# A chunked delta-rule recurrence: outputs and state taken from v and the old state through products of the inverse, instead of through u

## The edit

The output and the state are no longer reached through u. With T scaled by -0.01, and with v's sign turned by its own scale (-1 in place of 0.01), the kernel forms two products for each chunk, B = T'A (128 columns) and G = T'K (64 columns), 192 columns in one matmul (`outputs_and_keys`). Then it forms Q' = Q + K B and K' = K G, 256 columns in one matmul, with the sum Q folded in by one further pass (`through_keys`). With them y = Q' S + B v, and S = S + K' S + G v (`s_and_y`), both straight from v and the state.

The high and low parts of T, of u and of K' (`tT`, `u`, `kp`) give way to those of T, of the products and of Q' and K' (`inv`, `bg`, `qg`). A and K lie side by side in one buffer (`ak`) so that one operand holds both.

```diff
-            def tk(p):
+            def outputs_and_keys(p):
                 pe.wait_ge(t_lo, p.nth(1, 1))
+                pe.wait_ge(at_lo, p.nth(1, 1))
+                if not (isinstance(p.pair, int) and p.off < 1):
+                    pe.wait_ge(y_add, p.nth(J, 0))
+                rows = blocks(p.par)
+                for j in range(J):
+                    last = split_mm(y_ps[:, j * 3 * DS:(j + 1) * 3 * DS], cut(inv, ALL, j),
+                                    (rows[:, j, ATK_HI], rows[:, j, ATK_LO]), True, True)
+                last.then_inc(bg_mm, 1)
+
+            def through_keys(p):
+                pe.wait_ge(bg_lo, p.nth(1, 1))
...
+                def add(out_, lhsT, rhs, start=False):
+                    return nc.tensor.matmul(out_, lhsT, rhs, start=start, stop=False, skip_group_check=True)
+
+                add(b_ps[:, 0:J * C].rearrange("p (j q) -> p j q", j=J), fold, kqT[:, :, KQT_Q[p.par]], start=True)
+                places = b_ps.rearrange("p (k j q) -> p k j q", k=2, j=J)
+                rows = ak[p.par]
                 for j in range(J):
-                    rows = kn[p.par][:, j]
-                    last = split_mm(b_ps[:, j * C:(j + 1) * C], (rows[:, 0:2 * DS], rows[:, 2 * DS:4 * DS]),
-                                    cut(tT, ALL, j), True, True)
-                last.then_inc(kp_mm, 1)
+                    hi, lo = rows[:, j, 7 * DS:9 * DS], rows[:, j, 5 * DS:7 * DS]
+                    whole, part = (m[:, j].rearrange("p (k q) -> p k q", k=2) for m in bg)
+                    add(places[:, :, j], lo, whole)
+                    add(places[:, :, j], hi, whole)
+                    last = add(places[:, :, j], hi, part)
+                last.then_inc(qg_mm, 1)
 
-            def u_and_qs(p, j):
-                if j == 0:
-                    pe.wait_ge(kp_lo, p.nth(1, 1))
-                    pe.wait_ge(v_lo, p.nth(J, 2))
...
-                split_mm(u_ps, cut(tT, ALL, j), cut(v[p.par], ALL, j), True, False)
-                mm(u_ps, kp[:, j], s_hi[p.par], False, False)
-                mm(u_ps, kp[:, j], s_lo[p.par], False, True).then_inc(u_mm, 1)
-
             def s_and_y(p, j):
-                pe.wait_ge(u_lo, p.nth(J, j + 1))
-                mm(y_ps, kqT[:, j, KQT_Q[p.par]], s_hi[p.par], True, False)
-                mm(y_ps, kqT[:, j, KQT_Q[p.par]], s_lo[p.par], False, False)
-                rows = kn[p.par][:, j]
-                for w, m in ((0, 0), (1, 0), (0, 1)):
-                    last = nc.tensor.matmul(s_ps[p.par], rows[:, 2 * w * DS:2 * (w + 1) * DS], u[m], ...)
-                last.then_inc(s_mm, 1)
-                pe.wait_ge(at_lo, p.nth(1, 1))
-                split_mm(y_ps, cut(at[p.par], ALL, j), u, False, True).then_inc(y_mm, 1)
+                if j == 0:
+                    pe.wait_ge(qg_lo, p.nth(1, 1))
+                    pe.wait_ge(v_lo, p.nth(J, 2))
...
+                mm(y_ps, qg[:, 0, j], s_hi[p.par], True, False)
+                mm(y_ps, qg[:, 0, j], s_lo[p.par], False, False)
+                hi, lo = cut(v[p.par], ALL, j)
+                if j == 0 or more(p):
+                    add(qg[:, 1, j], s_hi[p.par])
+                    add(qg[:, 1, j], s_lo[p.par])
+                    add(bg[1][:, j, C:2 * C], hi)
+                    add(bg[0][:, j, C:2 * C], hi)
+                    add(bg[0][:, j, C:2 * C], lo).then_inc(s_mm, 1)
+                split_mm(y_ps, (bg[0][:, j, 0:C], bg[1][:, j, 0:C]), (hi, lo), False, True).then_inc(y_mm, 1)
```

The order of TensorE's step:

```diff
                     kq_transposes(t, 1)
+                if prev:
+                    outputs_and_keys(p)
+                if main:
                     v_half(t, 1, 1)
-                if prev:
-                    tk(p)
-                if main:
                     products(t)
                     k_half(t, 0, 0)
                 if prev:
-                    u_and_qs(p, 0)
+                    through_keys(p)
...
                     double_blocks(t, 2)
                 if prev:
-                    u_and_qs(p, 1)
+                    s_and_y(p, 1)
                 if main:
                     couple_blocks(t, 3)
                     r_half(t, 0, 0)
-                if prev:
-                    s_and_y(p, 1)
-                if main:
                     double_blocks(t, 3)
```

```diff
-            def kp_high(p):
-                copy(kp, b_ps[:, 0:J * C].rearrange("p (j q) -> p j q", j=J), scale=-LR).then_inc(kp_hi, 1)
-            def u_high(p, j):
-                copy(u[0], u_ps).then_inc(u_hi, 1)
+            def bg_high(p):
...
+                copy(own[:, :, 0:C], made[:, :, 0:C])
+                for k in range(2):
+                    last = copy(own[:, :, C + k * DS:C + (k + 1) * DS], made[:, :, C:C + DS])
+            def qg_high(p):
+                copy(qg, b_ps.rearrange("p (k j q) -> p k j q", k=2, j=J)).then_inc(qg_hi, 1)
+            def bg_low(p):
...
+                rest(lo[:, :, 0:C], made[:, :, 0:C], hi[:, :, 0:C])
+                rest(pairs[0], made[:, :, C:C + DS].unsqueeze(2).to_broadcast([P, J, 2, DS]), pairs[1]).then_inc(bg_lo, 1)
+            def qg_low(p):
+                rest(qg[low], b_ps[low].rearrange("p (k j q) -> p k j q", k=2, j=J), qg[low]).then_inc(qg_lo, 1)
```

More of the change, by code:

```diff
@@ L134, in build @@
         kq32 = sb("kq32", [P, J, KQ])
-        kn = [sb(f"kn{i}", [P, J, 5 * DS], F32R) for i in range(2)]
+        ak = [sb(f"ak{i}", [P, J, 9 * DS], F32R) for i in range(2)]
+        AT_HI, AT_LO = slice(0, 3, 2), slice(1, 4, 2)
+        ATK_HI, ATK_LO = slice(0, 5, 2), slice(1, 6, 2)
+        K_HI, K_LO, K_LO2, K_HI2 = 4, 5, slice(5, 7), slice(7, 9)
+        K_HILO, K_LOHI = slice(4, 6), slice(6, 8)
         qn = sb("qn", [P, J, 2 * DS], F32R)
@@ L145, in build @@
         at32 = kq32
-        at = [halves(f"at{i}", [P, J, C]) for i in range(2)]
         z = sb("z", [P, LEVELS + 1, C])
@@ L151, in build @@
         ox, lastT = turn[:, 0], turn[:, 1]
-        tT = halves("tT", [P, J, C])
-        kp = sb("kp", [P, J, C], F32R)
+        inv = halves("inv", [P, J, C])
+        bg = halves("bg", [P, J, 2 * C])
+        qg = sb("qg", [P, 2, J, C], F32R)
+        fold = sb("fold", [P, P], F32R)
         act32 = sb("act32", [P, CC, TT])
@@ L161, in build @@
         s_lo = [sb(f"s_lo{i}", [P, D], F32R) for i in range(2)]
-        u = halves("u", [P, D])
         x_res = sb("x_res", [P, 2, J, D])
@@ L167, in build @@
         s_ps = [pb(f"s_ps{i}") for i in range(2)]
-        u_ps = pb("u_ps")
-        y_ps = u_ps
+        y_ps = pb("y_ps")
         x_ps = pb("x_ps")
@@ L250, in build @@
         t_lo = sem("t_lo")
-        kp_mm = sem("kp_mm")
-        kp_hi = sem("kp_hi")
-        kp_lo = sem("kp_lo")
+        bg_mm = sem("bg_mm")
+        bg_hi = sem("bg_hi")
+        bg_lo = sem("bg_lo")
+        qg_mm = sem("qg_mm")
+        qg_hi = sem("qg_hi")
+        qg_lo = sem("qg_lo")
+        fold_done = sem("fold_done")
         v_mm = sem("v_mm")
@@ L269, in build @@
         g_silu = sem("g_silu")
-        u_mm = sem("u_mm")
-        u_hi = sem("u_hi")
-        u_lo = sem("u_lo")
         s_mm = sem("s_mm")
@@ L303, in xt_bank, with more, blocks @@
             return bank(n + -1, f"xt{1 - j if swapped else j}")
+        def more(p):
+            return not (isinstance(p.pair, int) and p.off == NT - 1)
+        def blocks(par):
+            return ak[par].rearrange("p j (b e) -> p j b e", e=DS)
         block = ctx.enter_context(nc.Block())
@@ L360, in _ @@
             nc.gpsimd.memset(strict, 1.0).then_inc(const0, 1)
-            for k, value in enumerate((EPS, LR, -0.5, 1.0)):
+            for k, value in enumerate((EPS, -1.0, -0.5, 1.0)):
                 nc.gpsimd.memset(small[:, k], value)
@@ L367, in norm_scalars @@
                 mean, var = mv[:, :, 0], mv[:, :, 1]
-                eps, lr, power, one = (small[:, k] for k in range(4))
+                eps, minus, power, one = (small[:, k] for k in range(4))
                 pool.wait_ge(mv_done, n.nth(1, 1))
@@ L385, in norm_scalars @@
                 pool.wait_ge(st_step, n.nth(steps, 5))
-                nc.gpsimd.tensor_tensor(st[:, 3], st[:, 2], lr, ALU.mult).then_inc(st_done, 1)
+                nc.gpsimd.tensor_tensor(st[:, 3], st[:, 2], minus, ALU.mult).then_inc(st_done, 1)
             def xn_low(n):
@@ L406, in at_low @@
                 pool.wait_ge(at_hi, t.nth(1, 1))
-                nc.gpsimd.tensor_tensor(at[t.par][1], at32, at[t.par][0].bitcast(F32),
-                                        ALU.subtract).then_inc(at_lo, 1)
+                rows = blocks(t.par)
+                nc.gpsimd.tensor_tensor(rows[:, :, AT_LO], at32.rearrange("p j (b e) -> p j b e", e=DS),
+                                        rows[:, :, AT_HI].bitcast(F32), ALU.subtract).then_inc(at_lo, 1)
             def act_low(t, m):
@@ L583, in at_high @@
                 act.wait_ge(at_ev, t.nth(1, 1))
-                copy(at[t.par][0], at32).then_inc(at_hi, 1)
```

(122 more changed lines are left out.)

## The program it belongs to

```python
def step(W, qkv):                      # one row; W is B x 512 x 64
    q_t, k_t, v_t = qkv
    y_t = jnp.einsum('bds,bs->bd', W, q_t)
    pred = jnp.einsum('bds,bs->bd', W, k_t)
    W = W - 0.01 * (pred - v_t)[:, :, None] * k_t[:, None, :]
    return (W, y_t)
...
xn = _layernorm(x)
s = xn + ys                            # keys, values, queries: projections of a scaled layer norm of xn
g = _silu(sigmoid(xr @ W_r.T) * (relu(xk @ W_k.T)**2 @ W_v.T))
return x + s * g                       # xr, xk mix each row of xn with the row before
```

## Where the time went without the edit

| what | value |
| --- | --- |
| median of 3 runs | 1216.38 us (1214.83 to 1218.26) |
| the profiled execution: its time, its span | 1215.19 us, 1213.2 us |
| PE (TensorE matmul) busy | 1185.6 us, 98% |
| PEld (weight load) busy | 1034.8 us, 85% |
| DVE (VectorE) busy | 932.7 us, 77% |
| ACT (ScalarE) busy | 686.2 us, 57% |
| POOL (GpSimd) busy | 584.5 us, 48% |
| chain of work that ended last | PE 97%, DVE 2% |
| granted TensorE clock, mean | 0.993 of full |

### One profiled run, no edit

The page is one execution under the profiler, slowest core; times in us unless marked ns, Lnnn a source line. Parts: engine busy times, 40 slices in busy tenths (PEclk is TensorE's granted clock), DMA queues, the critical chain, the costliest instruction groups (busy, mean ns, idle before and its releaser), DMA issues.

```text
span 1213.2 us, 21445 instructions
## 1 busy us (share of the span) xinstructions
PE 1185.6 (98%) x6994; PEld 1034.8 (85%) x6994; DVE 932.7 (77%) x1859; ACT 686.2 (57%) x1436; POOL 584.5 (48%) x629
## 2 busy tenths in 40 slices
PE   6899999999999999999999999999999999999995
PEld 5788888888888888888888888888888888888884
DVE  8777887777887777887777887777877777877752
ACT  7655555655556655556655556655556655556541
POOL 3654544553545453545454545554445544445531
PEclk9999999999999999999999999999999999999997
DMA  5111110111110111110111110111110111111000
GB/s 193 36 52 45 52 45 31 38 43 52 44 51 20 50 43 52 43 52 17 52 43 52 43 52 17 52 43 52 43 52 17 52 43 52 43 52 35 23 21 27
DMA packets 29796, 55.39 MB, mean 46 GB/s; under 512 B 2384, under 2 KB 3024, under 8 KB 29776
## 3 DMA queue, kind: packets, MB, share of 16 engines
q1 hardware_dynamic: 28800, 54.53, 12.5%
q10 hardware_dynamic: 976, 0.60, 0.2%
HBM read 38.35 MB, written 16.78 MB: 45 GB/s over the span
## 4 chain that ended last, share of the span: by engine, by line
PE 97%; DVE 2%; ACT 0%; issue 0%; POOL 0%; POOLq 0%; DVEq 0%
PE f_ps L1113 62%; PE u_ps L1113 13%; PE a_ps L1113 5%; PE s_ps L1326 4%; PE x_ps L1287 3%; PE f_ps L1147 2%; PE a_ps L1282 2%; PE b_ps L1113 2%; PE b_ps L1254 1%; PE a_ps L1254 1%; PE b_ps L1294 1%; PE f_ps L1167 1%; PE x_ps L1270 1%; DVE act L852 0%; DVE bn L812 0%
## 5 line engine op out<-in xcount | busy, mean ns | idle before, releaser
L941 DVE TENSOR_TENSOR ypick<-x_ps,pick 128x256 f32<-128x256 f32 x192 | 80.4, 419 | 159.4 <-PE x_ps L1287 159.4
L402 POOL TENSOR_TENSOR v_lo<-v,v_hi 128x512 fp32r<-128x512 f32 x64 | 96.5, 1508 | 218.5 <-ACT v_hi L495 218.5
L852 DVE SCALAR_TENSOR_TENSOR mix<-xt,rest_mu,mix 128x256 f32<-128x256 f32 x128 | 169.8, 1367 | 1.3 <-ACT mix L495 1.3
L416 POOL TENSOR_TENSOR actT_lo<-act,actT_hi 128x512 fp32r<-128x512 f32 x64 | 92.0, 1439 | 149.5 <-ACT actT_hi L625 149.5
L1113 PE MATMUL f_ps<-xkT_hi,wfk_lo 128*128 128x256 f32 x512 | 151.3, 295 | 0.0
L1113 PE MATMUL f_ps<-xkT_lo,wfk_hi 128*128 128x256 f32 x512 | 144.4, 282 | 0.0
L1113 PE MATMUL f_ps<-xkT_hi,wfk_hi 128*128 128x256 f32 x512 | 144.4, 282 | 0.0
L422 POOL TENSOR_TENSOR o<-o,g 128x512 f32<-128x512 f32 x64 | 88.0, 1375 | 81.7 <-DVE o L987 81.7
L495 ACT ACTIVATE turn<-a_ps 128x256 f32<-128x256 f32 x192 | 73.0, 380 | 90.3 <-PE a_ps L1282 90.3
L1113 PE MATMUL f_ps<-wr_hi,xrT_lo 128*128 128x512 f32 x256 | 111.7, 436 | 0.0
L495 ACT ACTIVATE u_hi<-u_ps 128x512 fp32r<-128x512 f32 x64 | 38.3, 599 | 127.8 <-PE u_ps L1113 127.8
(11 more groups left out here) (189 smaller groups left out, 3528.5 us busy)
## 6 DMA issues: line engine op xcount, KB each, us to landing
x_in<-x SPq DMA_DIRECT2D x32, 512.0 KB, 3.4
x_res<-x SPq DMA_DIRECT2D x32, 512.0 KB, 4.4
out<-o SPq DMA_DIRECT2D x64, 256.0 KB, 2.0
stage<-Wv_t SPq DMA_DIRECT2D x2, 512.0 KB, 6.8
g<-Wfk_t SPq DMA_DIRECT2D x2, 512.0 KB, 10.7
x_res<-Wfv_t SPq DMA_DIRECT2D x2, 512.0 KB, 14.0
gate_r<-Wr_t SPq DMA_DIRECT2D x1, 512.0 KB, 12.0
o<-Wr_t SPq DMA_DIRECT2D x1, 512.0 KB, 12.7
```

The source lines that it names most:

```text
L402: nc.gpsimd.tensor_tensor(v[t.par][1][:, j], v32, v[t.par][0][:, j].bitcast(F32), ALU.subtract).then_inc(v_lo, 1)
L416: nc.gpsimd.tensor_tensor(actT[1][:, half], act32[:, half], actT[0][:, half].bitcast(F32), ALU.subtract).then_inc(act_lo, 1)
L852: last = V.scalar_tensor_tensor(own[:, c], xt[:, c, 0:TT], rest_mu[:, mu, c:c + 1], own[:, c], ALU.mult, ALU.add)
L941: V.tensor_tensor(ypick, x_ps[:, 0:C].unsqueeze(1).to_broadcast([P, 2, C]), pick[:, i - 1], ALU.mult).then_inc(picked, 1)
```

## Forecast, written ahead of the run

TensorE was taken to bound the kernel throughout; 14.4 us from its passes over 32 tiles and the 2.8 us wait for u's low part summed to about -16 us, giving 1200 us, range 1192 to 1209 us.

## On the chip

About level: a run takes 0.37% more time than it did.

| what | before | after |
| --- | --- | --- |
| median | 1216.38 us | 1220.62 us (1218.69 to 1223.02) |
| ratio to before | | 1.0037, 95% interval 1.0025 to 1.005 |
| span of the profiled execution | 1213.2 us | 1217.0 us |
| first kq pass of the last tile | at 1152.74 us | at 1160.12 us |
| from there to the end | 60.5 us | 56.9 us |

What follows compares the result with a forecast made beforehand.

Steps and rivals of the forecast that it cites:

- The count of TensorE's passes: In each tile, 6.6 us of TensorE passes removed and 6.1 us added, saving 0.45 us a tile, 14.4 us over 32.
- The saving at the end: The wait for u's low part goes, 2.8 us in all, much of it in the uncovered last recurrence.
- New waits look covered: Evictions of the new products have over 3 us to land; those of Q' and K' have 2 us for about 1.5.
- one r half, 1.4 us: Moving the second chunk together leaves this cover between the inverse's third coupling and its sum, as later levels have already.
- VectorE and ScalarE lose a little work: Claim that each of these two engines loses a little work; no size given.
- The way to a slower time: 192-column passes or eviction of Q' and K' cost TensorE 0.6 us more a tile: 1219 us; slower by over 0.3%: 0.05.

## Afterwards

### Why the prediction was wrong

The prediction had four steps: count the passes, find what else leaves, show that new waits are covered, add up. It gave 1200 us; the kernel took 1220.62 us, where the one before took 1216.38.

**The count of TensorE's passes was right.** It put a step's saving at 0.45 us, from 0.23 us for a 512-column pass, 0.12 us for 256 columns and 0.11 to 0.12 us for 192. Measured, the exchanged passes fell by 0.44 us a step, and with the passes between their groups the stretch fell from 8.77 to 8.22 us, 0.55 us. The 192-column passes took 0.12 us each.

**The saving at the end was right in kind.** It put 2.8 us on the wait for u that vanishes. From the last tile's first pass to the end the kernel fell from 60.5 to 56.9 us, 3.6 us in all, with a last step's saving in it.

**"New waits look covered" failed, and with it the sign.** Two new waits of TensorE, which the prediction had put at nothing, ate 0.77 us of every step.

Some names first. Each of the inverse's six levels is a coupling on TensorE (`couple_blocks`), ScalarE's copy of its result, and a sum on TensorE (`double_blocks`) that needs this copy. An r half is six passes of the r projection.

The main cause is the place of the second chunk's ten passes. The prediction said that moving them ahead of the third coupling leaves one r half, 1.4 us, between the third coupling and its sum, as later levels have. That is true of this one hop and beside the point. Behind the third coupling ScalarE has 4.2 us of other work in its fixed order (key mix, state, high part of the next tile's rows, two squares) before its copy for the fourth sum. It can start none of it sooner, since the third copy stands ahead of it. The eight passes that used to lie behind the third coupling gave that row its time; now ScalarE idled 2.19 us ahead of the third coupling and was late for the fourth sum by 0.49 us a step. With the state's five of the ten passes put back behind the r half, and the output's five left ahead of the coupling, this wait was gone and the kernel took 1206.44 us, 14.2 us less. So the new algebra with another placement is faster than the kernel before (ratio 0.991).

The second wait, 0.28 us a step ahead of the next tile's first v passes, comes by way of VectorE and GpSimd. The prediction said only that VectorE and ScalarE lose a little work. They do: VectorE's busy time fell from 932.7 to 897.6 us. But its work ahead of the step's end got slower where it counts: two subtractions for the key mix took 2.94 us instead of 2.05 us, as more of GpSimd's output work now ran beside them, and the product that the first v passes wait for came late. A late start is not the reason, as VectorE began the two 0.55 us earlier against the step's end than before. With GpSimd's multiplication left out for the second chunk the subtractions took 1.85 us, this wait was gone, and the kernel took 1206.93 us. The Trainium skill, "SBUF — State Buffer", section "SBUF: two separate sides", says that VectorE's instructions with two inputs in SBUF and GpSimd's that read it share a pair of ports that is an exclusive lock for a whole instruction. The trace is in line with it, as far as GpSimd's rough spans tell: the first of the two began at 640.46, while GpSimd's multiplication ran until 641.15, and the pair ended at 643.40, 0.55 us behind GpSimd's addition at 642.85, where one such subtraction alone takes 0.68 us.

What brought GpSimd's work under the subtractions goes back to the same placement. GpSimd starts from ScalarE's two squares, and these stand in ScalarE's row behind the third coupling. Counted back from the tile's last sum they began 11.84 us ahead of it before the change and 11.15 us after, and GpSimd's multiplication 6.82 and 6.15 us. With all ten passes put back behind the r half these two were at 11.87 and 6.80 us, the subtractions took 2.05 us, and the wait was gone; the kernel took 1220.96 us all the same, since the third coupling then waited 0.87 us a step for VectorE's selection from the sum right before it, with nothing between. With five passes on each side ScalarE waited 0.55 us for the state's passes, the squares were at 11.16 us, and the wait of 0.28 us stayed.

The sum closes: -0.55 + 0.49 + 0.28 + 0.05 (at two passes that transpose the rows of keys and queries) = +0.27 us a step, against 0.26 us measured. Over the 29 steps after the first two, which hardly changed, that is the 7.4 us of the steps, and less the 3.6 us at the end it is the 3.8 us between the two spans.

The way to a slower time that the prediction named was more cost in the 192-column passes or in the eviction of Q' and K', ending at 1219 us. That time lies near the measured one by chance: neither of the two made TensorE wait in the steps.

What is open: no run had both waits gone and no new one in their place. By the waits above it would be a step of about 36.0 us (36.84 less 0.49, 0.28 and 0.05) and some 1195 us, an estimate. That the two squares' delay is what moved GpSimd's work under the subtractions is read from the traces of kernels that differ in placement; no run brought the squares forward and changed nothing else. The run that delayed the squares further, by putting the fourth copy ahead of them, is in line with it: the fourth sum no longer waited, but the squares began 10.96 us ahead of the last sum, the mixes and subtractions took 3.66 and 3.15 us a pair (2.85 and 2.94 us in the changed kernel), and the kernel took 1230.28 us.

### What to carry to other kernels

Where TensorE's passes serve as cover for the hops of another chain, moving a group takes cover from one hop and gives it to another. Check each hop on both sides of the old place and the new one, and not only the hop itself but all the work that stands in the helping engine's order between one wait and the next. Here the same ten passes, all ahead of the inverse's third coupling or all behind it, gave 1221 us, and five on each side 1206 us. An engine's row can also be held by a second input further on: with five on each side ScalarE waited 0.55 us for the state's passes, and one of the two waits stayed. Work saved on TensorE is worth nothing where such a wait ends last; read the steps from start to start, as the list of waits showed 0.2 us of a loss of 0.49 us.

### What the runs showed of the hardware

A float32r pass of 192 columns takes as long as one of 256 (0.12 us), and one of 128 columns 0.10 us, against 0.23 us for 512 columns: below 256 columns a narrower pass is hardly cheaper. A 128x512 subtraction on VectorE took 0.68 us by itself (the shortest of its group) and 1.46 us in the mean of the changed kernel, where most ran beside GpSimd; less GpSimd work in one place (1.4 us of multiplication a step) gave back 0.43 us of every step on TensorE, though TensorE itself waits for nothing that this multiplication makes.
